# A transformer block on eight cores: the second piece's transposes moved behind the first piece's projections, and another fixed order of the attention's steps

## The diff under test

The string of steps and the string of banks are replaced by others of the same length with the same steps in them, in another order. The new order was searched with longer assumed landing times of the DMAs. In the new order the q projection of the first piece is the first step; on TensorE the transposes of the second piece stand no longer ahead of the first piece's K projection in the list (which was the list's first step) but ahead of the first projection of the second piece. No instruction is added, removed or resized.

```diff
--- before.py
+++ after.py
@@ -175,14 +175,14 @@
 
 
 STEPS = (
-    "KQ3Q1KY42NNN1532eNbae4Xa5f6bdfcgc6Qd7grW12KWeaRrRWWr734RrWtW5bfRtrcRtt6rWLtgLtRtrtdWRtttWrW7WxRtWttttmVLtxtLtt"
-    "tVttsmxtmtxtttxtmtttmsstxStSStssLktpptmLStskstSstpkxptstSStptLkmSstptSSktptssstpxtsLktmptsstpsLtSStsStSxStpppt"
-    "StsSStsppStmStSstkSstzpppxpptmstssktSLkstzpppLtstSStSstSSpptStSstsstxLssBpptmStsstSLStzppppkppxLstmStSstSstsst"
-    "kSpkpptsstsStSstppStSstsSxtSpptmstSStsStSzxpppptmSstskttstppktStStStsttStSppkpxttststtSttsSttxsppppmstStStsttt"
-    "ssppStmtSttsstxSppsxsSSSkzpkpmmsSsSkSpppssSskzpkpTpSsSSsSkJppksSppkppkpnzzo")
+    "Q12YKQN3e4aKN5N123Nfbe4caf5Xr6bWc6dWWdQgrg1R7R72WKerarWR34WR5rtWLbRtttrfRtrctt6rLWtgtdRW7WtRWttWttxxtmttmtxttt"
+    "txVtLttstLstmttsxtmstmstxVStmStSstskStpkptstSSktSLstpxptstSStLmptSktpptskktssstpxtzptLmstsptLsstSStSStSStSStpp"
+    "ptsStSstzLpxpptkmstBSStssktpppLpptxmStsstsstpkpststLSLStSStpLpstxStSsstStsSpptmStSStssktSpppkpppxtmStsstksstpp"
+    "pStStsstSStspppStxStsStsStsSpptmStsLstSstzkpppxpptmstStststtktSsttkxsppptStSttstStSttstSppmtStSsttsttstSpxpppm"
+    "StststtxtstSStsppmSkSSSsxzkkppmSsssSzpppkSkSskSzppTpSssssSJkppSspkknppppzzo")
 BANKS = (
-    "02102102102102102102102102102102102102102102102102102102102102102102102102102102102102102102102102102102102102"
-    "1021021021021021021021021021021021021021021034210341203412034123041230")
+    "01201201201201201201201201201201201201201201201201201201201201201201201201201201201201201201201201201201201201"
+    "2012012012012012012012012012012012012012012340123402134021430213402134")
 
 
 def attention_plan():
@@ -1633,7 +1633,7 @@
                 elif what == "o_rows":
                     weight_rows(1, 0, u)
                 elif what == "project":
-                    if u == 0 and n == 1:
+                    if u == 1 and PROJECTED[1, n] < PROJECTED[1, 1 - n]:
                         tokens_turned(1)
                     project(u, n)
                 elif what == "tokens_turned":
```

## What the kernel has to compute

```python
x = x + 0.5 * ffn(layernorm(x))      # routes the 127 heaviest of 1024 tokens through a small attention and a GELU MLP
x = x + attn(layernorm(x))
x = x + 0.5 * ffn(layernorm(x))

def attn(x):                         # T = 1024, D = 128, H = 16, hd = 8
    q, k, v = proj(Wq, bq), proj(Wk, bk), proj(Wv, bv)
    q = q * cos + rotate_half(q) * sin
    k = k * cos + rotate_half(k) * sin
    scores = where(causal, einsum('bhqd,bhkd->bhqk', q, k) / sqrt(hd), -inf)
    out = einsum('bhqk,bhkd->bhqd', softmax(scores), v).transpose(0, 2, 1, 3).reshape(B, T, D)
    return einsum('btd,ed->bte', out, Wo) + bo
```

## The kernel as it stood

| what | value |
|---|---|
| time, median of 3 runs | 232.08 us (231.13 to 232.25) |
| the profiled execution | 233.32 us, span of its slowest core (core 0) 231.6 us |
| spans of cores 0 to 7 | 231.6, 226.1, 228.1, 226.3, 228.6, 231.2, 230.4, 227.5 us |
| mean granted TensorE clock of cores 0 to 7 | 0.971, 0.997, 0.990, 0.992, 0.985, 0.978, 0.985, 0.999 |
| busy over the span, core 0 | PE 92%, DVE 76%, ACT 61%, POOL 34% |
| busy in 50 to 60 us, core 3 | PE 7.26, DVE 8.35, ACT 6.15, POOL 5.66 of 10 us |
| busy in 60 to 70 us, core 3 | PE 9.38, DVE 7.63, ACT 6.41, POOL 8.36 of 10 us |
| busy in 80 to 90 us, core 3 | PE 9.97, DVE 9.97, ACT 7.50, POOL 3.83 of 10 us |
| busy in 110 to 150 us, core 3 | PE 40.00, DVE 33.18, ACT 28.41, POOL 10.87 of 40 us |
| busy in 150 to 190 us, core 3 | PE 39.67, DVE 24.61, ACT 31.14, POOL 14.33 of 40 us |

### One profiled run, no edit

One profiled execution on the slowest core, in us unless ns is written; L12 is line 12 of the kernel. 1 busy time (PEld: TensorE's weight loads), 2 busy tenths in 40 slices (PEclk: granted clock), 3 DMA queues, 4 the chain that ended last, 5 costly groups with the idle time before them and its releaser, 6 DMA issues.

```text
span 231.6 us, 5267 instructions; the slowest of 8 cores (226.1 to 231.6 us)
## 1 busy us (share of the span) xinstructions
PE 212.2 (92%) x1807; PEld 120.5 (52%) x1807; DVE 175.3 (76%) x607; ACT 141.9 (61%) x336; POOL 78.7 (34%) x185
## 2 busy tenths in 40 slices
PE   6598999887898699999999999999999998799995
PEld 2256777556485244433553454455445554387772
DVE  5895787487969769998978968978760289887843
ACT  4368477326493366677748849768889844206931
POOL 4971470033886214321141332124126252005000
PEclk9959999999999859999999999999999999999999
DMA  2799998000334312301023030000000000000000
GB/s 98 226 323 211 172 170 155 4 0 1 117 104 156 104 55 67 90 12 45 5 73 84 1 104 3 0 5 1 4 4 5 0 3 0 3 0 1 3 0 24
DMA packets 10257, 14.08 MB, mean 61 GB/s; under 512 B 2310, under 2 KB 8198, under 8 KB 9974
## 3 DMA queue, kind: packets, MB, share of 16 engines
q1 hardware_dynamic: 10230, 13.74, 22.8%
HBM read 8.27 MB, written 1.70 MB: 43 GB/s over the span
## 4 chain that ended last, share of the span: by engine, by line
PE 65%; DVE 11%; DMA 6%; ACT 6%; SPq 4%; issue 3%; POOL 3%; DVEq 0%; POOLq 0%
PE psum L1213 44%; PE psum L1568 14%; ACT shared L1062 4%; DMA rb<-in_rb 3%; DMA qk_parts<-parts_cmp 3%; DVE parts_cmp L747 3%; SPq L471 1%; DVE slots_t L767 1%; PE psum L1585 1%; SPq L477 1%; PE psum L1301 1%; DMA q<-qk_parts 1%; POOL rstd L586 1%; DVE scr L732 1%; SPq L464 1%
## 5 line engine op out<-in xcount | busy, mean ns | idle before, releaser
L938 DVE CUSTOM_DVE_ANT_0 hidden<-psum,diagmask 128x128 bf16<-128x128 f32 (+7 forms) x128 | 89.4, 754 | 16.9 <-PE psum L1213 14.6
L1150 ACT ACTIVATE shared<-psum 128x512 f32<-128x512 f32 x108 | 57.9, 609 | 10.4 <-PE psum L1213 9.9
L1213 PE MATMUL psum<-k,q 128*128 128x512 bf16 (+2 forms) x192 | 50.4, 337 | 1.5 <-DVE mx L938 0.9
L1213 PE MATMUL psum<-q,k 128*128 128x512 bf16 (+3 forms) x192 | 47.8, 338 | 1.4 <-DMA q<-qk_parts 1.4
L1213 PEld LDWEIGHTS psum<-q,k 128*128 128x128 bf16 x192 | 17.2, 100 | 23.2 <-ACT shared L1150 7.5
L1568 PE MATMUL psum<-shared,v 128*32 128x256 f32 (+1 forms) x480 | 28.7, 362 | 0.2 <-ACT rope_c L1173 0.2
L1213 PE MATMUL psum<-ones 128*128 128x512 bf16 x85 | 26.9, 448 | 2.1 <-DVE ones L880 2.1
L1213 PEld LDWEIGHTS psum<-k,q 128*128 128x128 bf16 x192 | 16.1, 99 | 20.3 <-DVE mx L938 10.3
L667 POOL TENSOR_SCALAR_AFFINE_SELECT shared<-shared 128x512 f32<-128x512 f32 x24 | 15.0, 638 | 32.0 <-ACT shared L1150 26.8
L1150 ACT ACTIVATE parts_cmp<-psum 128x512 f32<-128x512 f32 x36 | 20.4, 608 | 4.3 <-PE psum L1213 4.2
L1568 PEld LDWEIGHTS psum<-shared,v 128*32 128x32 f32 x480 | 13.1, 110 | 10.9 <-issue 3.4
(11 more groups left out here) (224 smaller groups left out, 350.6 us busy)
## 6 DMA issues: line engine op xcount, KB each, us to landing
k<-qk_parts SPq DMA_DIRECT2D x21, 96.0 KB
q<-qk_parts SPq DMA_DIRECT2D x21, 96.0 KB
q<-q_rest SPq DMA_DIRECT2D x1, 1792.0 KB
k<-k_rest SPq DMA_DIRECT2D x1, 1792.0 KB
qk_parts<-parts_cmp SPq DMA_DIRECT2D x12, 128.0 KB, 2.2
masks<-in_masks SPq DMA_DIRECT2D x1, 1024.0 KB, 8.3
rope_c<-in_rope SPq DMA_DIRECT2D x1, 1024.0 KB, 8.9
xa<-in_x SPq DMA_DIRECT2D x2, 256.0 KB, 3.4
```

What stands on the lines that cost most here:

```text
L938: V.tensor_tensor_reduce(out=junk_v[:, x % 3, 0:n], in0=psum[:, first_bank:first_bank + (n + 511) // 512].rearrange("p a c -> p (a c)")[:, ...
L1150: A.activation(kept(e)[:, n * m:n * m + n, 0:512 // n], bank(BANK_OF["st", e, m][0]).rearrange("p (j q) -> p j q", j=n), ACT.Exp, scale=SC ...
L1213: return M.matmul(out, w, m, start=start, stop=stop)
```

## Forecast, written ahead of the run

The prediction saw TensorE as full from about 80 to 187 us, leaving its idleness at 50 to 80 us and the clock open. It summed 232.1 - 0.9 - 0.6 = 230.6 us, range 228.3 to 233.2 in 8 of 10 cases.

## Timing with the edit

Faster: a run takes 1.1% less time than it did.

| what | before | after |
|---|---|---|
| time, median of 6 runs each | 232.92 us (231.13 to 246.63) | 230.19 us (228.35 to 230.85) |
| ratio after to before, 95% interval | | 0.9892 (0.9845 to 0.9939) |
| profiled execution, its slowest core's span | 233.32 us, 231.6 us | 228.98 us, 227.3 us |
| spans of cores 0 to 7 | 231.6, 226.1, 228.1, 226.3, 228.6, 231.2, 230.4, 227.5 | 227.0, 226.2, 226.6, 225.8, 225.7, 227.3, 227.0, 225.5 |
| "attention" below, by core of the profiled execution: shortest, mean, longest | 136.7, 138.6, 141.0 us | 136.0, 136.5, 137.1 us |

What follows compares the result with a forecast made beforehand.

Steps and rivals of the forecast that it cites:

- the term for the waiting and the clock: Second term, near 80 us: more time for transfers shortens TensorE's wait for q on some cores, counted as 0.6 us.
- From 80 to 187 us nothing can be gained: TensorE is busy without a break from about 80 to 187 us, so reordering the same instructions gives nothing back there.
- The first projections start 1.25 us earlier, worth 0.9 us: First term: first projections start at 50.09 us without awaiting the second piece's transposes, 1.25 us earlier; 0.9 us at the end.
- A load of q lands late on core 0: Core 0 waits for a load of q landing at 80.09 us; TensorE is busy 7.36 of 10 us there.
- A fifth of 3.1 us, 0.6 us, since every core must be spared: Share of the low-clock loss after the q wait counted as regained: 0.6 us, as the slowest core gains only if all do.
- The 3.1 us for the low clock: Work lost per 10 us at clock 0.69 in the stretch after core 0's wait for q: about 3.1 us.
- Cores 0, 5 and 6 are slow by the clock: The slowest cores, 0, 5 and 6, all show the low-clock loss; undisturbed cores end 3 to 5 us earlier.
- The other side: Late score tiles or transfers prolong idling near 75 us and low clock: 233.6 us; slower by over 0.5% given 0.16.

Runs made afterwards that it cites:

- the first four experiments: Kernel before with moved transposes: 232.17 us; kernel after with transposes put back: 231.02; kernel before with small DMA ahead: 231.37; kernel before with six extra matmuls: 231.24.

## Looking back

### Why the prediction was right, and which of its steps were not

The forecast was 230.6 us, faster, from 0.9 us for the earlier projections and 0.6 us for less waiting and a better clock. Measured were 230.19 us and a ratio of 0.9892 (0.9845 to 0.9939). The sign held and the time was met. The gain was larger than the 1.5 us of the sum, about 2.5 us by the ratio and 2.1 us by the slowest core, and the term for the waiting and the clock was too small; that the time was met even so is in part luck, as the three runs it was reckoned from had a median of 232.08 us and all six had 232.92.

**Main cause.** On the in-order DMA queue a small DMA of 3 KB that TensorE needs at once stood behind six loads, and the loads stood behind stores whose landing varies (longest 2.7 us on one core, 4.6 us on another). TensorE waited 1.4 us or more at about 77 to 80 us on five of eight cores, and on two of them its granted clock was from then on at the lower level (0.50, 1.2 GHz) for 6.8 us. The new order issues the small DMA ahead of the loads, and the loads still land in time (the longest wait for a load of q was 0.3 us). That the place in the queue matters is shown by putting the small DMA back behind the loads in the new order, in the DMA queue alone: 234.66 us instead of 230.19. That the place alone isn't enough is shown by moving it ahead in the old order: TensorE then waited for a load of q instead, and the slowest core went from 230.28 to 229.63 us, where the whole change brings 228.17. The Trainium skill, in "SBUF — State Buffer", The DMA setup-cost knee, says that every DMA pays about 2 us whatever its size; the traces agree, the 3 KB transfer held TensorE until 2.4 us after its issue.

**"From 80 to 187 us nothing can be gained": nearly right.** TensorE is busy 59.98 of 60 us in 90 to 150 us before and 59.75 after on core 3. But on the slow cores the clock was at 0.50 in and behind the wait (77.8 to 84.7 us on core 6, 79.3 to 86.1 on core 0), and that was recovered.

**"The first projections start 1.25 us earlier, worth 0.9 us": the start nearly right, the worth not settled.** They start 1.04 us earlier on core 3, counted from the first transposes (0.83 us by the trace's own time), but the second piece's transposes now stand behind them, TensorE waits 0.47 us for ScalarE's copy of those, and the second piece's projections end where they did (55.04 against 54.81 us). What follows, the stores to DRAM, needs both pieces. The transposes alone on the old order gave a ratio of 0.999 (0.9948 to 1.0032), no gain in the kernel's time that the runs can tell, and about 0.4 us of a core (median span 227.8 against 228.2 us). On the new order they are worth 0.4 us of a core by the runs on two chips (median 226.6 against 227.0) and 1.0 us by those on one (226.5 against 227.5, from cores that kept the high clock).

**"A load of q lands late on core 0": right place, wrong DMA.** The chain named the load, and I took the name. The step that waited needs only the small DMA queued behind it. It mattered: what helps first is the order in the queue, not an earlier load.

**"A fifth of 3.1 us, 0.6 us, since every core must be spared": too small.** The new order with the transposes left where they were took the slowest core from 230.28 to 229.03 us and had a ratio of 0.9941 (0.9903 to 0.998). The step that failed is the share of a fifth: with one cause in one place of the queue, all cores were spared the long wait together, and the longest attention of a core ("attention" is a core's time from the end of the first feed-forward layer to that of the attention) fell from 141.0 us before to 137.1 after the whole change. The 3.1 us for the low clock was near: of the cores that waited 1.4 to 1.6 us for the small DMA, two kept the clock and took 138.1 and 138.4 us, and two had 6.8 us at 0.50 and took 140.5 and 141.0. That idleness brings the low clock is shown by six extra matmuls in the wait, with no other change: no core's clock fell there, and the slowest core went from 230.28 to 229.33 us, with a ratio of 0.9951 (0.9913 to 0.999).

**"Cores 0, 5 and 6 are slow by the clock": half right.** Core 5 had waited 3.4 us for an input load at the start and began the attention 3.5 us later than core 3; its attention took 138.2 us, near the mean, though its clock too was at 0.50 for 3.4 us. Cores 0 and 6 are slow by the wait and the clock. Spans of cores mix late starts with slow stretches.

**The other side, "one core still idles at about 75 us and the low clock lasts longer, 233.6 us"** came in part: in the new order three of eight cores had 3.4 us at 0.50 at about 70 us, and their attention took 137.1 us where four of the others took 136.0. But this costs less than what went, and 233.6 us did not come. Moving only the small DMA ahead in the old order shows another form of it: the loads of the third unit then came too late on all eight cores (0.8 to 1.8 us) and the ratio was 0.9972 (0.994 to 1.0004).

**What stays open.** The ratios of the new order without the moved transposes and of the whole change (0.9941 and 0.9892) have overlapping intervals. Of the slowest core's 2.1 us the new order brings 1.25 us without them, and the 0.9 us that are left were measured on different chips. So the transposes' share in the time rests on the cores' spans and isn't settled. Of the 0.7 us that the shortest attention gained, about 0.4 us are the transposes' (136.0 us with them, 136.4 without); the other 0.3 us belong to the rest of the order and weren't traced further. Nor was the low clock at about 70 us, about 1.1 us of a core, which is the next thing to remove.

### What to carry to other kernels

On an in-order DMA queue put the small transfer that an engine is about to need ahead of bulk loads that wait for something else, and read the queue's own timeline before believing the name that the chain gives to a wait. Moving it alone may only bring the next DMA to the front, so check that the bulk loads still land in time. If a wait can't be removed, filling it with matmuls on a free bank can pay (here 0.95 us of the slowest core), and the gain must be read from the slowest core, not from one core's trace.

### What the runs showed of the hardware that was not expected

**A third granted clock, 0.81, set off by a detail of the order.** On two other chips than that of the first four experiments the kernel before took 246.8 to 248.5 us in all of 18 runs. In each, between one and four pairs of cores (0 and 1, 2 and 3, 4 and 5, 6 and 7) stood at 245 to 247 us and a mean clock near 0.87, the others at 226 to 234 us. In the trace of the new order with the transposes put back, the clock of such a core falls to 0.81, between the two levels, at about 55.5 us and stays there to about 215 us. It falls behind the run of sixteen float32 projection matmuls, 3.62 us without a break. With the transposes between them (two runs of 1.99 us and a wait of 0.47 us) no core showed it: none in 32 runs of four kernels, 14 of these runs on the two chips where the kernel before always did. The kernel after took 230.12 us there against 247.27 of before. The only single-factor pair is the one on the new order (230.12 against 246.83 us); that the unbroken run is what sets it off is my reading and was not tested. On the first chip it was rare, 2 of 35 runs of the kernel before, each with the four cores of one die, and none of 32 runs of three other kernels with the unbroken run; so the 12 runs there without it say little, and the evidence is the 14 runs on the other two chips.

The Trainium skill, in "TensorE: Matmul & The Clock Gate", Seeing it yourself, describes a peak-current limiter that takes a whole die to 13/16 of the clock once three of its cores run dense matmuls. The level agrees (0.81). The reach does not: here it took pairs of cores, and in the trace cores 0 and 1 ran at 0.81 while cores 2 and 3 of the same die never did (core 3 kept 1.00 throughout the attention); the measurement decides.

**More work, less time.** Six matmuls whose results nobody reads (1.3 us together) took 0.95 us off the slowest core over the runs, and 2.7 us off the longest attention of a core in the traced executions, where the clock kept its upper level.
